# Feed-forward input prepared by token-row chunks and transposing transfers instead of TensorE transposes

### What is the reference?

```python
h = layernorm(x) * (1 + ca) + sa
x = x + ga * attention(h)                 # (4, 2048, 512)
h = layernorm(x) * (1 + cb) + sb          # layer norm 2
hidden = silu(h @ W1.T) * (h @ W3.T)      # (4, 2048, 2048)
hidden = fwht(hidden)                     # Walsh-Hadamard along the last axis
x = x + gb * (hidden @ W2.T)
```

### Which lines change?

For all steps but the first, layer norm 2 is done on chunks of 128 token rows from both token tiles (`xc`, four chunks for a step, two buffers). Scale and shift are rows (`ab2`, prepared once in DRAM and loaded for each batch), applied by VectorE with the normalisation in two scalar_tensor_tensor operations for each tile's rows. GpSimd makes the four sums on the token rows, ScalarE and VectorE write the high and low halves to `rows2`, and SyncE stores a chunk to DRAM (`h_dram`). Seven transposing transfers then fill `hop` from `h_dram`, one for each operand, each issued when the operand has been used for the last time in the step. TensorE's transposes and ScalarE's `modulate2` for these steps are gone. The chunk steps are spread over the hidden steps of both halves, and three of the seven weight loads of a down projection are issued by ScalarE. TensorE waits for each operand's transfer at the start of a step.

```diff
+            def store_chunk(st, i):
+
+                g = TC * (st - 1) + i
+                sp.wait_ge(chunk_lo[g % 2], 3 * (g // 2 + 1))
+                if i == 0 and st > 1:
+                    for j in range(7):
+                        sp.wait_ge(hop_in[j], 16 * st)
+                sp.dma_start(h_dram[P * i:P * (i + 1)], rows2[g % 2].rearrange("p j k w -> p (j k w)")
+                             ).then_inc(chunk_out[g % 2], 16)
+
+            operand_used = {B11: p1_ready, B21: p2_ready, T2: p6_ready, T1: p7_ready, T3: p7_ready, T4: p4_ready, B22: p3_ready}
+
+            def turn(st, j):
+
+                if j == B11:
+                    for i in range(2):
+                        sp.wait_ge(chunk_out[i], 32 * st + 16)
+                sp.wait_ge(operand_used[j], HC * st)
+                at = T * STAGED.index(j)
+                sp.dma_start_transpose(hop[:, j], h_dram[:, at:at + T]).then_inc(hop_in[j], 16)
+
             for st in range(NS):
+                more = st < NS - 1
+                if st == 0 or more and st % 2 == 1:
+                    load_shift_scale((st + 1) // 2)
...
@@ -576,20 +631,35 @@
                 for half in range(2):
                     hb = 2 * st + half
                     for m in range(HALF):
+                        if half == 1 and m == HALF - 1 and more:
+                            for j in (B11, B21, T2, T1, T3):
+                                turn(st + 1, j)
                         if HALF * hb + m + 3 < NS * HC:
-                        if half == 0 and m == 0 and st < NS - 1:
-                            sp.wait_ge(t2_ready, 2 * KC * (st + 1))
-                            for i in range(2):
-                                sp.dma_start(xh[i].rearrange("p a b -> p (a b)"), x1_dram[2 * st + 2 + i]
-                                             ).then_inc(xh_in[i], 16)
+                        if half == 0 and m == 5 and more:
+                            store_chunk(st + 1, 0)
+                            load_chunk(st + 1, 2)
+                        if half == 1 and m == 1 and more:
+                            store_chunk(st + 1, 2)
+                            if st < NS - 2:
+                                load_chunk(st + 2, 0)
+                        if half == 1 and m == 4 and more:
+                            store_chunk(st + 1, 3)
+                            if st < NS - 2:
+                                load_chunk(st + 2, 1)
...
-                    for r in range(7 * hb + 4, min(7 * hb + 11, 14 * NS)):
+                    if half == 0 and more:
+                        store_chunk(st + 1, 1)
+                        load_chunk(st + 1, 3)
+                    if half == 1 and more:
+                        for j in (T4, B22):
+                            turn(st + 1, j)
+                    for r in range(7 * hb + 7, min(7 * hb + 11, 14 * NS)):
                         load_w2(r)
...
+            def chunk_sums(st, i):
+
+                g = TC * (st - 1) + i
+                pool.wait_ge(chunk_lo[g % 2], 3 * (g // 2) + 2)
+                (b11, b21), (b12, b22) = ([xc[g % 2][:, u, 256 * h:256 * (h + 1)] for h in range(2)] for u in range(2))
+                nc.gpsimd.tensor_tensor(b11, b12, b11, ALU.subtract).then_inc(h2_sum, 1)
+                pool.wait_ge(h2_sum, 8 + 4 * g + 1)
+                nc.gpsimd.tensor_tensor(b12, b22, b12, ALU.subtract).then_inc(h2_sum, 1)
+                pool.wait_ge(h2_sum, 8 + 4 * g + 2)
+                nc.gpsimd.tensor_tensor(b22, b22, b11, ALU.subtract).then_inc(h2_sum, 1)
+                pool.wait_ge(h2_sum, 8 + 4 * g + 3)
+                nc.gpsimd.tensor_tensor(b21, b21, b22, ALU.subtract).then_inc(h2_sum, 1)
+
...
-                        if half == 1 and more and it == 5:
-                            combine_h(st + 1, 0)
+                        if more and half == 0 and it == 3:
+                            chunk_power(st + 1, 1)
+                        if more and half == 0 and it in (4, 7):
+                            chunk_sums(st + 1, it // 7)
+                        if more and half == 1 and it == 2:
...
+            def load_w2(r):
+
+                hb, i = divmod(r, 7)
+                if r >= 4:
+                    act.wait_ge(used[(r - 4) % 7], 2 * ((r - 4) // 7 + 1))
+                act.dma_start(w2_buf[r % 4].rearrange("p t q l w -> p (t q l w)"),
+                             w2_dram[hb % 2, W2_ORDER[i]].rearrange("p t w -> p (t w)")).then_inc(w2_in[r % 4], 16)
+
+            def chunk_high_blocks(st, i):
+
+                g = TC * (st - 1) + i
+                act.wait_ge(ln2_done, 2 * TC + 2 * (g + 1))
+                if g >= 2:
+                    act.wait_ge(chunk_out[g % 2], 16 * (g // 2 + 1))
+                else:
+                    act.wait_ge(h2_done, 4)
+                copy(rows2[g % 2][:, 0:2, :, 0:P], xc[g % 2][:, 0].rearrange("p (j k w) -> p j k w", j=2, k=2)
+                     ).then_inc(chunk_hi[g % 2], 1)
+                copy(rows2[g % 2][:, 2, :, 0:P], xc[g % 2][:, 1, 256:].rearrange("p (k w) -> p k w", k=2)
+                     ).then_inc(chunk_hi[g % 2], 1)
+
+            def chunk_high_sums(st, i):
+
+                g = TC * (st - 1) + i
+                act.wait_ge(h2_sum, 8 + 4 * (g + 1))
+                copy(rows2[g % 2][:, 3:7, :, 0:P], xc[g % 2].rearrange("p u (j k w) -> p (u j) k w", j=2, k=2)
+                     ).then_inc(chunk_hi[g % 2], 1)
+
+            def chunk_turn(st, half, it):
+
+                if half == 0 and it == 2:
+                    chunk_high_blocks(st, 0)
+                if half == 0 and it == 5:
+                    chunk_high_sums(st, 0)
+                    chunk_high_blocks(st, 1)
+                if half == 0 and it == HALF:
+                    chunk_high_sums(st, 1)
+                if half == 1 and it == 0:
+                    chunk_high_sums(st, 2)
+                    chunk_high_blocks(st, 3)
+                if half == 1 and it == 3:
+                    chunk_high_sums(st, 3)
...
-                    if half == 1 and more:
-                        for j in range(2, KC):
-                            modulate2(st + 1, 1, j, 1 + 2 * (j % 2))
-                    if half == 1 and more:
-                        high_h_blocks(st + 1, 1)
+                    load_w2(7 * hb + 4)
+                    load_w2(7 * hb + 5)
...
+            def chunk_statistics2(st, i):
+
+                g = TC * (st - 1) + i
+                dve.wait_ge(xc_in[g % 2], 16 * (g // 2 + 2))
+                for u in range(2):
+                    done(nc.vector.bn_stats(stats[:, 6 * u:6 * u + 6], xc[g % 2][:, u, :]))
+                at = 4 * (g % 2)
+                for u in range(2):
+                    done(nc.vector.bn_aggr(mv[:, at + 2 * u:at + 2 * u + 2], stats[:, 6 * u:6 * u + 6]))
+                nc.vector.tensor_scalar(var_eps[:, 2 * (g % 2):2 * (g % 2) + 2],
+                                        mv[:, at:at + 4].rearrange("p (u s) -> p u s", s=2)[:, :, 1], EPS, None, ALU.add
+                                        ).then_inc(ln2_var, 1)
+                dve.wait_ge(rows_in, 16 * (NB - 1) + 16 * (st // 2 + 1))
+                for u in range(2):
+                    nc.vector.scalar_tensor_tensor(out=xc[g % 2][:, u, :], in0=xc[g % 2][:, u, :],
+                                                   scalar=mv[:, at + 2 * u:at + 2 * u + 1], in1=ab2[:, 1],
+                                                   op0=ALU.subtract, op1=ALU.mult).then_inc(chunk_scaled, 1)
+
+            def chunk_normalise(st, i):
+
+                g = TC * (st - 1) + i
+                dve.wait_ge(ln2_rstd, 2 + g + 1)
+                for u in range(2):
+                    dve.wait_ge(chunk_scaled, 2 * g + u + 1)
+                    nc.vector.scalar_tensor_tensor(out=xc[g % 2][:, u, :], in0=xc[g % 2][:, u, :],
+                                                   scalar=rstd[:, 2 * (g % 2) + u:2 * (g % 2) + u + 1], in1=ab2[:, 0],
+                                                   op0=ALU.mult, op1=ALU.add).then_inc(ln2_done, 1)
+
+            def chunk_low_blocks(st, i):
+
+                g = TC * (st - 1) + i
+                x, r = xc[g % 2], rows2[g % 2]
+                dve.wait_ge(chunk_hi[g % 2], 3 * (g // 2) + 1)
+                nc.vector.tensor_tensor(r[:, 0:2, :, P:], x[:, 0].rearrange("p (j k w) -> p j k w", j=2, k=2), r[:, 0:2, :, 0:P],
+                                        ALU.subtract).then_inc(chunk_lo[g % 2], 1)
+                dve.wait_ge(chunk_hi[g % 2], 3 * (g // 2) + 2)
+                nc.vector.tensor_tensor(r[:, 2, :, P:], x[:, 1, 256:].rearrange("p (k w) -> p k w", k=2), r[:, 2, :, 0:P],
+                                        ALU.subtract).then_inc(chunk_lo[g % 2], 1)
+
+            def chunk_low_sums(st, i):
+
+                g = TC * (st - 1) + i
+                x, r = xc[g % 2], rows2[g % 2]
+                dve.wait_ge(chunk_hi[g % 2], 3 * (g // 2 + 1))
```

(146 more changed lines are left out.)

34 lines of the change are left out of this document (15 added, 19 removed).

### Where does the old version spend its time?

One profiled execution on the slowest core, in us unless ns is written; L12 is line 12 of the kernel. 1 busy time (PEld: TensorE's weight loads), 2 busy tenths in 40 slices (PEclk: granted clock), 3 DMA queues, 4 the chain that ended last, 5 costly groups with the idle time before them and its releaser, 6 DMA issues.

```text
span 2534.1 us, 37184 instructions
## 1 busy us (share of the span) xinstructions
PE 2502.0 (99%) x14384; PEld 1408.2 (56%) x14384; DVE 1822.0 (72%) x2254; ACT 1092.1 (43%) x1570; POOL 972.4 (38%) x692
## 2 busy tenths in 40 slices
PE   7999999999999999999999999999999999999999
PEld 2444444444444756657475665747566574756656
DVE  7988888988776675767667676756757675675655
ACT  3224535445465253444425344442534444253433
POOL 0114435345574343235234423523442352344323
PEclk9999999999999999999999999999999999999999
DMA  7353564656556325323532532353353235324321
GB/s 257 128 171 93 170 209 127 207 166 195 182 203 241 103 102 197 111 84 119 193 103 102 195 113 84 117 195 102 103 193 115 84 114 198 102 103 158 117 85 71
DMA packets 154521, 361.93 MB, mean 143 GB/s; under 512 B 56937, under 2 KB 72681, under 8 KB 146801
## 3 DMA queue, kind: packets, MB, share of 16 engines
q1 hardware_dynamic: 154352, 359.67, 41.8%
HBM read 287.26 MB, written 59.80 MB: 137 GB/s over the span
## 4 chain that ended last, share of the span: by engine, by line
PE 95%; POOL 2%; DMA 1%; issue 1%; DVE 1%; ACT 0%; SPq 0%; POOLq 0%; ACTq 0%; DVEq 0%
PE bank L1915 15%; PE bank L1913 15%; PE bank L1917 15%; PE bank L1992 8%; PE bank L1991 8%; PE bank L1989 8%; PE bank L1695 7%; PE bank L1696 7%; PE bank L1697 7%; PE bank L1872 2%; PE bank L1874 2%; PE bank L1873 2%; PE bank L1703 1%; POOL arena L740 1%; DMA arena<-w_att 1%
## 5 line engine op out<-in xcount | busy, mean ns | idle before, releaser
L1913 PE MATMUL bank<-arena 128*128 128x512 f16 x1792 | 679.2, 379 | 0.6 <-ACT arena L800 0.6
L1915 PE MATMUL bank<-arena 128*128 128x512 f16 x1792 | 679.2, 379 | 0.0
L1917 PE MATMUL bank<-arena 128*128 128x512 f16 x1792 | 679.2, 379 | 0.0
L800 ACT ACTIVATE arena<-bank 128x512 f32<-128x512 f32 (+1 forms) x502 | 297.1, 596 | 862.6 <-PE bank L1917 696.5
L1991 PE MATMUL bank<-arena 128*128 128x256 f16 x1792 | 488.5, 273 | 0.0
L1992 PE MATMUL bank<-arena 128*128 128x256 f16 x1792 | 488.5, 273 | 0.0
L1989 PE MATMUL bank<-arena 128*128 128x256 f16 x1792 | 488.4, 273 | 0.0
L800 ACT ACTIVATE arena<-arena 128x512 f16<-128x512 f32 (+3 forms) x440 | 386.8, 923 | 125.1 <-POOL arena L771 39.9
L766 POOL TENSOR_TENSOR arena<-arena 128x512 f32<-128x512 f32 x64 | 95.2, 1487 | 608.3 <-DVE arena L1598 409.3
L1695 PE MATMUL bank<-arena 128*128 128x512 f16 x768 | 293.3, 382 | 4.9 <-DVE arena L1198 4.8
L1696 PE MATMUL bank<-arena 128*128 128x512 f16 x768 | 293.2, 382 | 0.0
(11 more groups left out here) (170 smaller groups left out, 3556.9 us busy)
## 6 DMA issues: line engine op xcount, KB each, us to landing
arena<-w_scratch SPq DMA_DIRECT2D x128, 896.0 KB, 4.6
arena<-w_scratch SPq DMA_DIRECT2D x112, 512.0 KB, 3.5
arena<-x SPq DMA_DIRECT2D x32, 1024.0 KB, 6.2
arena<-x_scratch SPq DMA_DIRECT2D x30, 1024.0 KB, 7.0
x_scratch<-arena SPq DMA_DIRECT2D x16, 1024.0 KB, 3.9
w_scratch<-arena SPq DMA_DIRECT2D x8, 1792.0 KB, 7.1
arena<-w SPq DMA_DIRECT2D x8, 1024.0 KB, 4.9
arena<-w2t SPq DMA_DIRECT2D x8, 1024.0 KB, 7.1
```

Source lines behind the costliest of these rows:

```text
L800: return nc.scalar.activation(dst, src, ACT.Copy, scale=scale)
L1913: nc.tensor.matmul(psum[:, :], buf[:, kk, 2 * w, :], hop[:, h, 2 * kk, :], start=(first and kk == 0), stop=False, skip_group_check=True)
L1915: nc.tensor.matmul(psum[:, :], buf[:, kk, 2 * w, :], hop[:, h, 2 * kk + 1, :], start=False, stop=False, skip_group_check=True)
L1917: end = nc.tensor.matmul(psum[:, :], buf[:, kk, 2 * w + 1, :], hop[:, h, 2 * kk, :], start=False, stop=(last and kk == 1), skip_group_chec ...
```

### What were the times without the change?

| | before |
|---|---|
| time, median of 3 runs | 2535.86 us (2535.53 to 2537.76) |
| profiled execution, its own time | 2535.91 us |
| its span | 2534.1 us |
| granted TensorE clock, mean | 0.997 of full speed |
| PE busy | 2502.0 us, 99% |
| DVE busy | 1822.0 us, 72% |
| ACT busy | 1092.1 us, 43% |
| POOL busy | 972.4 us, 38% |
| PE share of the chain that ended last | 95% |
| DMA, mean | 143 GB/s |

### What was predicted before the run?

TensorE was taken to bound the kernel: 2535.9 us less 24.5 us of transposes gives 2511.4 us, and 4 us for VectorE's waits and the transfers together gives about 2515 us, 2509 to 2537 us in 8 of 10 cases.

### Faster or slower?

Slower: a run takes 1.6% more time than it did.

| | before | after |
|---|---|---|
| time, median | 2535.7 us (2535.16 to 2537.76, 4 runs) | 2571.47 us (2567.04 to 2591.57, 4 runs) |
| profiled execution, its own time | 2535.91 us | 2567.58 us |
| granted TensorE clock, mean | 0.997 | 0.993 |
| PE share of the chain that ended last | 95% | 83% |

The ratio is 1.0156 (95% interval 1.0129 to 1.0182): the change made the kernel slower, by about 36 us.

The account below looks back on a forecast made before the run.

Parts of the forecast that it names:

- TensorE bounds the second stage, and the transposes on it are worth 24.5 us: Second stage: TensorE busy 99% of the span; transposes leave its chain, 3.5 us in each of seven steps, 24.5 us.
- VectorE's extra work costs short waits only, 3 to 8 us: Second-stage steps: VectorE, 72% busy, gets about 19 us of scalar_tensor_tensor operations each; waits of 3 to 8 us in all.
- Seven transposing transfers of 3.5 MB just fit into the down projection: Down projection: transfers take about 33 us of some 37 us, landing just in time; some waits at a step's start possible.
- The way to the other side: Shared DMA engines: last operands land 5 us late in seven steps; with VectorE's 8 us, 18.5 us more, 2554 us.
- Waits cost what they last: Not stated in the prediction; its sum counted waits in microseconds and had no term for TensorE's clock.

### Why was the prediction wrong?

The prediction had TensorE as the bound, 24.5 us of transposes as the gain, and 3 to 8 us of short waits as the price; it forecast 2515 us, 2509 to 2537 us. The kernel took 2571.5 us, 36 us more than before.

The main cause of the measured outcome: the new work makes TensorE stand still for 50.3 us in the second stage, where it stood for 0.6 us (25.0 us mostly behind VectorE's new pieces, 17.9 us for weights that land late, 7.4 us mostly for the first chunk's load), and lose about 8 to 12 us more at the lower clock behind those waits. For the two profiled executions, 2567.6 - 2535.9 = 31.7 us: -24.5 us (transposes) - 5.1 us (a wait in the attention stage) + 49.7 us (new waits) + 8 to 12 us (the clock: the share missing from the granted clock in stretches of 5 us, times TensorE's busy time for the lower figure and times the whole stretch for the upper one) = 28 to 32 us. With all the chunk work, the transposing transfers included, left out, the kernel took 2504.25 us.

Point by point:

- *TensorE bounds the second stage, and the transposes on it are worth 24.5 us.* Right: with the chunk work left out the kernel came 31 us below the one before, which is the 24.5 us of transposes and about 5 us from the attention stage, which the prediction had not looked at.
- *VectorE's extra work costs short waits only, 3 to 8 us, as it has room on average.* This step failed: the term was mis-sized. It measured 23.4 us for two waits in each of seven steps, 2.08 us and 1.26 us, and a further 6.57 us where the first chunk's load comes late. The mechanism was named (a statistics block in one piece ahead of work that the next hidden step needs), but it was weighed by the 72% average of VectorE and not by the slack at the place. The slack can be read: a piece of 5.05 us in place of 0.31 us of idle time gave 2.08 us of wait, one of 4.05 us (one chunk's scaling cut to two columns) gave 1.09 us, and one of 4.2 us in another hidden step 1.26 us; each time the delay less the wait is about 2.65 us. A piece of up to about 3 us would have been free there, and two of the pieces that the change put there are longer. The longest is so long in part because VectorE was held beside GpSimd's sums: the same block took 3.3 us with GpSimd idle, which by this slack would have cost about 0.3 us of wait in place of 2.08 us (an estimate, not tested). The prediction did not ask what GpSimd does at the place.
- *Seven transposing transfers of 3.5 MB just fit into the down projection.* Right for themselves: from the first issue to the last landing they took 27 to 36 us in a step, where 33 us were forecast, and TensorE never waits for an operand. What they do to others was missed. The way to the other side that the prediction named, operands 5 us late, did not happen; the weights of the running down projection came late. The three weight loads that ScalarE issues for each of these down projections took 6 to 15 us with the transfers in flight, and TensorE waited 17.9 us in four steps. With the transposing transfers alone left out, the loads landed in 4.5 us (median), these waits vanished and the time fell to 2550.1 us.
- *Waits cost what they last.* This was silent in the sum, and wrong: behind a wait of 6.34 us for weights the granted clock was 0.50 for some 5 us, and it fell behind the three other waits of 3.9 us and more too.

What stays open: whether the weight loads lose by a shared queue or by the engines' time, since the DMA engines are busy throughout at 90 to 141 GB/s in that stretch. With all weight loads issued by SyncE behind the transfers the kernel took 2597.24 us, with waits of its own making. How SyncE's loads would fare ahead of the transfers wasn't tried. That GpSimd's sums hold VectorE, and that the first chunk's late load costs the 6.57 us, is read from the trace alone.

### What carries over to other kernels?

Before work is put on an engine that has room on average, find what the bounding engine needs next from it and measure the slack at that place; cut the new work into pieces shorter than that, or put them behind the operation that is needed. Take the length of a piece as it runs there, beside the other engines' work, and not from a mean. When a transfer is made to replace work of the bounding engine, ask which other transfers are due in the same stretch, not only whether it lands in time itself. A wait of the bounding TensorE can cost more than its length, because of the clock behind it.

### What did the runs show of the hardware?

- Some operations of VectorE that ran beside a GpSimd sum ended with it or after it: a tensor_scalar of 128x2 took 0.92 us in place of 0.17 us, two scalar_tensor_tensor operations of 128x512 together 2.41 us in place of 1.41 us, and one of 128x2 1.29 us where the one before it took 0.21 us. A tensor_tensor of 128x512 (L1595) took 1.75 to 1.76 us in the 14 cases beside a sum and 0.68 us in the 14 others. bn_stats beside the same sums kept its 0.69 us.
- Where it was not held, a scalar_tensor_tensor of 128x512 took 0.74 us and one of 128x2 0.21 us. The Trainium skill, page "VectorE: DVE Perf Modes", section "The TRN2 errata — SBUF-src ops pay a fixed extra latency per instruction", says that such operations are slower by a fixed cost for each instruction and not by a factor; the trace agrees in so far as about 0.2 us is left at two columns.
- The transposing transfers and the plain loads beside them both lost: in the step at 1165 us the five transfers ahead of ScalarE's loads landed in 4.3 to 7.7 us, the two beside them in 14.6 and 17.5 us, and the loads in 14.0 to 14.3 us.
- A transposing transfer holds SyncE at its issue: 3.2 us in the median and 13.7 us at most in the changed kernel, where a plain weight load took 0.3 to 0.6 us.
- With the transposing transfers left out, a wait of about 2.08 us was followed by the lower clock in four of seven steps (0.63 us for a matmul of 0.38 us); in the changed kernel it was not (granted clock 1.00 around the wait at 1017 us).
